# Seven stages of a decoder kernel in one block instead of seven, with the engines passing from stage to stage on the predecessor's last residual

## The chip, the cores and the metric

One core of a Trainium2 chip runs the whole program. The metric is the device time of one execution in microseconds (us), the median of several. The core has five engines with an instruction stream each: TensorE (PE), VectorE (DVE), ScalarE (ACT), GpSimd (POOL) and SyncE (SP), which here only issues transfers and handles semaphores. They order their work by semaphores alone.

## What is computed

Two decoder layers over `x` of 64 sequences, 128 positions and 128 channels, all float32 at the borders. Layer 0 has a causal self-attention with 16 heads, normalised queries and keys and a soft cap of 50; a cross-attention of 16 heads to a context of 77 positions, gated by an input and masked; and a gated feed-forward whose activations and weights are rounded to a 4-bit grid. Layer 1 has a self-attention with rotated queries and keys, a decoder block with a cross-attention to the same context, and a mixture of 8 experts with 2 chosen per token. Cut to its skeleton:

```
x = x + L0_attention(norm(x))
x = x + L0_cross(norm(x), ctx, gate, mask)
x = x + L0_ffn(norm(x))
x = x + L1_attention(norm(x))
x = x + L1_cross(norm(x), ctx)
x = x + moe(norm(x))
```

Every line needs only the residual `x` of the line above.

## The kernel before

`x` lies in SBUF for the whole run (`x_resident`, 128 partitions by 64 x 128 floats). The program is seven stages one after the other: `prepare` (weights are loaded, turned and folded), `l0_attention` (prefix a0), `l0_cross` (x0), `l0_ffn` (f0), `l1_attention` (a1), `l1_cross` (x1) and `moe` (m). A stage goes over all 64 sequences in quads of four (`moe` in groups of eight), software-pipelined: a few quads written out, a loop, a few quads written out. Within a stage each engine has a hand-written order, and semaphores count quads. Almost all of them are compared with loop variables that begin at 1, so they have to stand at 1 when the stage begins: these are the `counted` ones.

Each stage has a Block of its own, which gives each engine a piece of code that it jumps into and out of. All engines meet at the end of a Block (its cost is booked on the line of the `with`: L849, L298, L1112, L1560, L1961, L2225, L2838). Between two Blocks stand `end_pass` of the old stage and `start_pass` of the new one:

```
def start_pass(self):
    for k, sem in enumerate(self.counted):
        (self.nc.vector, self.nc.scalar, self.nc.gpsimd, self.nc.tensor, self.nc.sync)[k % 5].sem_inc(sem, 1)   # L70
    self.nc.all_engine_barrier()                                                                              # L71
def end_pass(self):
    self.nc.all_engine_barrier()                                                                              # L76
    self.nc.clear_and_free_semaphores(self.pass_sems)                                                         # L77
    self.nc.all_engine_barrier()                                                                              # L78
```

So between the last instruction of a stage and the first of the next lie four meetings of all engines, one clearing of a range of semaphores (by POOL, L77), and the increments that set the counted ones to 1, dealt out to the five engines in turn (L70). The last instruction of a stage is an addition to the residual on DVE (L408, L1503, L1913, L2184, L2774, L3211); DVE waits for its semaphore `x_out` before it leaves the Block.

SP issues the loads of a stage at the head of its Block: in x0 the context (L1151), four masks (L1156) and the gates (L1160) of each quad, two quads ahead; in f0 the expert weights for `moe` (L1600 to L1602); in x1 the context again (L2266). In `moe` it stores the result as it becomes ready (L2882), and the program ends when all stores have landed.

The first steps of a stage are short and serial. In x0: DVE takes statistics of the first quad (L1453), POOL makes shift and scale of them (L1423 to L1430), ACT normalises (L1341); beside this PE turns the first context (L1184), and ACT copies it (L1311) ahead of its normalising. In x1: DVE blanks a tile (L2806), then statistics (L2696), POOL (L2624 to L2633), ACT (L2533), and PE turns the context (L2280), which ACT copies (L2503) ahead of the normalising.

## Time and profile before

| | us |
|---|---|
| median of 3 runs | 2293.03 (2291.23 to 2293.17) |
| span of the profiled execution | 2295.1 |
| last arithmetic instruction (DVE L3211) begins | 2289.49 |

The page of the profiled execution gives its span and no other time of its own; the span stands 2.1 us above the median. PE is busy for 79% of the span, DVE 75%, ACT 65%, POOL 53%. The rows further down give starts in us from the beginning of the span. A bracket behind an instruction tells how long its engine had sat idle and what released it. Names ending in q are the engine's queue: semaphore, branch and DMA-issuing instructions, which are not counted as busy.

### The profile page before, as it was taken

To read this page: it belongs to the slowest core of one execution; us is meant where nothing else is said; L and a number is where in the kernel's file an instruction comes from. 1 tells how busy PE (TensorE), PEld (TensorE's weight loads), DVE (VectorE), ACT (ScalarE), POOL (GpSimd) and SP (SyncE) were. 2 spreads that over 40 slices of the span, in tenths; PEclk is the share of its full clock that TensorE was granted. 3 is DMA by queue.
4 is the path that set the end of the run, shared out by engine and by line. 5 is a ranking of instruction groups with operands and counts; after the bars stand their busy time and mean duration, and the time that the engine had idled before them with its cause. 6 is when DMAs were issued, how large, how long until landed. Compare 5 with 4: busy or idle time off the path is not lost. (4 is left out here: it accounts for less than half of the span.)

```text
span 2295.1 us, 51130 instructions
## 1 busy us (share of the span) xinstructions
PE 1817.0 (79%) x16165; PEld 1329.8 (58%) x16174; DVE 1722.4 (75%) x4051; ACT 1494.8 (65%) x2635; POOL 1210.7 (53%) x1170
## 2 busy tenths in 40 slices
PE   2777777699999953444478579999968999999998
PEld 2565665366666641222246457777745777777776
DVE  4899997488888859999867458888846665666653
ACT  1788888477777745555468567787725666666665
POOL 2566666388888856878768358888840000000000
PEclk8799999699999975555589789999989999999999
DMA  5000000111101020000000000000000000000000
GB/s 144 1 1 0 0 0 2 31 24 33 22 22 33 15 85 27 0 0 0 1 1 0 12 7 9 5 8 5 1 1 1 10 9 7 3 9 9 9 9 10
DMA packets 63116, 32.46 MB, mean 14 GB/s; under 512 B 27737, under 2 KB 59569, under 8 KB 63025
## 3 DMA queue, kind: packets, MB, share of 16 engines
q1 hardware_dynamic: 60576, 30.42, 4.9%
q10 hardware_dynamic: 2448, 0.90, 0.2%
q8 instruction: 47, 0.77, 0.1%
q14 instruction: 45, 0.36, 0.1%
HBM read 27.12 MB, written 4.19 MB: 14 GB/s over the span
## 5 line engine op out<-in xcount | busy, mean ns | idle before, releaser
L3188 DVE SCALAR_TENSOR_TENSOR m_z<-psum,bias_col,m_hb 128x304 f32<-128x304 f32 x256 | 135.0, 532 | 145.1 <-ACT m_hb L3033 137.9
L182 POOL TENSOR_SCALAR mln_ve<-mln_mv 128x4 f32<-128x4 f32 x16 | 3.8, 236 | 432.2 <-DVE mln_mv L160 432.2
L3033 ACT ACTIVATE m_hb<-psum,bias_col 128x304 f32<-128x304 f32 x256 | 131.3, 513 | 140.3 <-PE psum L2929 137.4
L2932 PE MATMUL psum<-m_xt,w_gate 128*128 128x304 f32 x512 | 174.3, 422 | 7.6 <-DVE m_z L3188 7.2
L1412 POOL TENSOR_TENSOR x_gated<-x_score,x_gate 128x1232 f32<-128x1232 f32 x64 | 168.5, 2633 | 13.5 <-ACT x_score L1347 10.5
L2929 PE MATMUL psum<-m_xt,w_fc 128*128 128x304 f32 x512 | 174.2, 422 | 0.6 <-ACT m_xt L3025 0.6
L2941 PE MATMUL psum<-m_hid,w_proj 128*128 128x304 f32 x512 | 170.2, 419 | 0.0
L1354 ACT COPY x_pT<-psum 77x512 f32<-77x512 f32 x256 | 136.2, 582 | 46.1 <-PE psum L1225 44.5
L470 POOL TENSOR_SCALAR_AFFINE_SELECT a_prob<-a_prob 128x1024 f32<-128x1024 f32 x128 | 137.5, 1096 | 53.9 <-ACT a_prob L515 53.1
L1419 POOL TENSOR_TENSOR x_gated<-x_gated,x_rden 128x1232 f32<-128x1232 f32 x64 | 143.8, 2247 | 36.1 <-DVE x_rden L1498 31.1
L509 ACT ACTIVATE a_prob<-psum 128x1024 f32<-128x1024 f32 x128 | 129.6, 1030 | 45.4 <-PE psum L619 25.1
L1225 PE MATMUL psum<-const,x_gated 128*77 128x128 f32 x1024 | 140.4, 281 | 4.1 <-ACT x_pT L1354 2.1
L1225 PEld LDWEIGHTS psum<-const,x_gated 128*77 128x77 f32 x1024 | 117.5, 151 | 39.4 <-issue 21.0
L515 ACT ACTIVATE a_prob<-a_prob 128x1024 f32<-128x1024 f32 x128 | 134.6, 1069 | 0.1
L2932 PEld LDWEIGHTS psum<-m_xt,w_gate 128*128 128x128 f32 x512 | 96.0, 190 | 46.6 <-DVE m_z L3188 14.8
L3040 ACT ACTIVATE m_hid<-m_z 128x304 f32<-128x304 f32 x256 | 114.8, 449 | 9.3 <-DVE m_z L3188 8.6
L2941 PEld LDWEIGHTS psum<-m_hid,w_proj 128*128 128x128 f32 x512 | 96.7, 190 | 32.6
L1620 PE MATMUL psum<-wq,f_xqT 128*128 128x512 bf16 x64 | 37.8, 590 | 93.8 <-DVE f_h L1848 67.5
L1480 DVE TENSOR_REDUCE x_mx<-psum 128x16 f32<-128x1232 f32 x64 | 91.8, 1434 | 23.4 <-PE psum L1213 22.7
L2929 PEld LDWEIGHTS psum<-m_xt,w_fc 128*128 128x128 f32 x512 | 90.1, 190 | 22.7 <-ACT m_xt L3025 1.0
L1492 DVE TENSOR_REDUCE x_den<-x_score 128x16 f32<-128x1232 f32 x64 | 91.3, 1427 | 15.8 <-ACT x_score L1347 15.8
L1486 DVE TENSOR_TENSOR x_score<-psum,x_mx 128x1232 f32<-128x1232 f32 x64 | 92.1, 1438 | 5.0 <-DVE x_mx L1480 1.1
(407 smaller groups left out, 5569.8 us busy)
## 6 DMA issues: line engine op xcount, KB each, us to landing
x_ctx<-in_ctx_dram SPq DMA_DIRECT2D x32, 154.0 KB
x_mask<-in_mask_BxSxS_ik_dram SPq DMA_DIRECT2D x64, 77.0 KB, 2.6
x_resident<-in_x_dram SPq DMA_DIRECT2D x8, 512.0 KB, 7.0
out_dram<-x_resident SPq DMA_DIRECT2D x8, 512.0 KB, 3.2
x_gate<-in_fside_BxSxS_dram SPq DMA_DIRECT2D x16, 154.0 KB, 2.5
w_fc<-in_L_ffn_w_c_fc_dram SPq DMA_DIRECT2D x1, 2048.0 KB, 9.2
w_gate<-in_L_ffn_w_gate_dram SPq DMA_DIRECT2D x1, 2048.0 KB, 14.2
const<-in_const_dram SPq DMA_DIRECT2D x1, 607.0 KB, 6.5
```

The lines of the kernel that those rows point to most:

```text
L470: pool.affine_select(out=v, in_=v, compare_op=ALU.is_ge, fill=0.0, base=0, pattern=[[0, 8], [1, P]], channel_multiplier=-1).then_inc(sem[" ...
L509: act.activation(prob[:, m % RING, :], psum[:, b0:b0 + 2, :].rearrange("p g t -> p (g t)"), ACT.Tanh, scale=S_SCALE).then_inc(sem["tanh"], UH)
L515: act.activation(v, v, ACT.Exp, scale=CAP).then_inc(sem["p"], UH)
L1225: ins = pe.transpose(psum[0:NCTX, TURN + j % 2, g * P:(g + 1) * P], gated[:, n % 2, at:at + NCTX], core.ident)
L1354: act.copy(pT[0:NCTX, n % 2, j, :], psum[0:NCTX, TURN + j % 2, :]).then_inc(sem["pT"], 1)
L1412: pool.tensor_tensor(heads(gated[:, n % 2, :]), heads(score[:, n, :]), bc(gate[q.s][:, n, :], 1, H), ALU.mult).then_inc(sem["gated"], UB)
L1419: pool.tensor_tensor(g, g, bc(rden[:, n % 2, :], 2, NCTX), ALU.mult).then_inc(sem["weighted"], UB)
L2929: pe.matmul(psum[:, 2 + k % 2, 0:N * K], core.w_fc[:, e, f * P:(f + 1) * P], rhs, start=True, stop=True).then_inc(sem["h_ps"], PER_STEP)
L2932: pe.matmul(psum[:, 4 + k % 2, 0:N * K], core.w_gate[:, e, f * P:(f + 1) * P], rhs, start=True, stop=True).then_inc(sem["g_ps"], PER_STEP)
L2941: ins = pe.matmul(psum[:, 6 + e % 2, 0:N * K], core.w_proj[:, e, f, :], hid[:, k % 4, :], start=(f == 0), stop=(f == NF - 1))
L3033: act.activation(hb[:, k % 2, :], psum[:, 2 + k % 2, 0:N * K], ACT.Identity, bias=bias[:, fcb + k:fcb + k + 1]).then_inc(sem["h"], PER_STEP)
L3188: dve.scalar_tensor_tensor(out=z[:, k % 2, :], in0=psum[:, 4 + k % 2, 0:N * K], scalar=bias[:, gb + k:gb + k + 1], in1=hb[:, k % 2, :], op ...
```

## The change

All seven stages stand in one Block. A stage becomes an object (`Stage`) with one function per engine, and each engine runs `prep, a0, x0, f0, a1, x1, m` straight through. The arithmetic and its order within a stage are unchanged on every engine, and the DMA issues stand in the same order on SP.

In place of the meetings, an engine enters a stage with one or two semaphore instructions: it waits for the last residual of the stage before (`over`; after `prepare`, for the last results of ACT, POOL and DVE), waits that the stage's semaphores have been opened, and reports itself in `entered`. Stages use two sets of semaphores in turn, `even` and `odd`. SP alone does the resetting: when all four other engines have entered stage n, it clears the set of stage n-1, and puts the counted ones of stage n+1 to 1. Only those of a0 are put to 1 by PE, at the very start. SP's own DMA issues of a stage come after its `follow` of that stage: those of x0 after the clearing of a0's semaphores and 43 increments (42 of f0's counted ones, the first having been merged into the clearing, and `opened`), those of x1 after 38 (37 of m's and `opened`). SP counts 31 for `x0`, 32 for `a1` and 62 for `x1` at other seams, with no load that its first quad needs behind them. The clearing at the very end (`end_pass` of `moe`) is gone.

```diff
+class Stage:
+    def begin(self, engine):
+        for sem in self.from_one:
+            engine.sem_inc(sem, 1)
+        engine.sem_inc(self.core.opened, 1)
+    def enter(self, engine):
+        self.before.over(engine)
+        engine.wait_ge(self.core.opened, self.place)
+        engine.sem_inc(self.core.entered, 1)
+    def over(self, engine):
+        engine.wait_ge(self.x_out, 1 + UNIT * (self.core.n_batch // QUAD))
+    def follow(self, sp, after):
+        sp.wait_ge(self.core.entered, 4 * self.place)
+        sp.sem_clear(range(self.before.every[0].num, self.before.every[-1].num + 1))
+        if after:
+            after.begin(sp)
...
-    core.end_pass()
...
-        core.start_pass()
-        block = ctx.enter_context(nc.Block())
-        @block.vector
-        def _(dve):
+    def vector(dve):
+        stage.enter(dve)
...
+    def over(engine):
+        engine.wait_ge(sem["done"], 3)
+        engine.wait_ge(sem["bo"], 18)
+        engine.wait_ge(sem["folded"], 1)
...
+        block = ctx.enter_context(nc.Block())
+        @block.tensor
+        def _(pe):
+            a0.begin(pe)
+            for stage in (prep, a0, x0, f0, a1, x1, m):
+                stage.tensor(pe)
...
+        @block.sync
+        def _(sp):
+            prep.sync(sp)
+            a0.follow(sp, x0)
+            x0.follow(sp, f0)
+            x0.sync(sp)
+            f0.follow(sp, a1)
+            f0.sync(sp)
+            a1.follow(sp, x1)
+            x1.follow(sp, m)
+            x1.sync(sp)
+            m.follow(sp, None)
+            m.sync(sp)
```

The order on SP from the loads of `x` to the first loads of x0, before. What stands in brackets are the semaphores that an instruction waits for; plain waits and increments have no row of their own.

```order
L914 DMA x_resident<-in_x_dram 128x8x128 x8
L849 UNCONDITIONAL_BRANCH
L1144 UNCONDITIONAL_BRANCH [waits barrier_Pool_Activation_PE_DVE_SP_release]
L1151 DMA x0_ctx0<-in_ctx_1024_dram 77x4x128
L1156 DMA x0_mask0<-in_mask_BxSxS2_ik1_dram 64x4x77 x4
L1160 DMA x0_gate0<-in_fside_BxSxS2_0_dram 128x4x77
```

The same place on SP, in the changed kernel:

```order
L942 DMA x_resident<-in_x_dram 128x8x128 x8
L114 ISA [waits entered] x2
L1177 DMA x0_ctx0<-in_ctx_1024_dram 77x4x128
L1182 DMA x0_mask0<-in_mask_BxSxS2_ik1_dram 64x4x77 x4
L1186 DMA x0_gate0<-in_fside_BxSxS2_0_dram 128x4x77
```

The two jumps and the meetings are gone; two clearings by SP (L114), each waiting for `entered`, have come ahead of the loads, with the increments of x0's set between them and those of f0's set behind the second.

The order on DVE from the end of a0 to the beginning of x0, before:

```order
L375 TENSOR_TENSOR a0_y1<-psum,a0_rden1 128x128
L408 TENSOR_TENSOR x_resident<-x_resident,psum 128x512
L298 UNCONDITIONAL_BRANCH
L1447 UNCONDITIONAL_BRANCH
L1453 BN_STATS x0_stats0<-x_resident 128x6 x4
L1456 MEMSET x0_spare 128x1
L1458 BN_AGGR x0_mv0<-x0_stats0 128x2 x4
L1538 MEMSET x0_v0 128x2560
L1465 TENSOR_SCALAR x0_neg0<-x0_mask0 128x616
```

The same place on DVE, in the changed kernel:

```order
L405 TENSOR_TENSOR a0_y1<-psum,a0_rden1 128x128
L438 TENSOR_TENSOR x_resident<-x_resident,psum 128x512
L1479 BN_STATS x0_stats0<-x_resident 128x6 x4
L1482 MEMSET x0_spare 128x1
L1484 BN_AGGR x0_mv0<-x0_stats0 128x2 x4
L1564 MEMSET x0_v0 128x2560
L1491 TENSOR_SCALAR x0_neg0<-x0_mask0 128x616
```

The first statistics of x0 follow directly on the last residual of a0; the arithmetic rows are the same.

## Rows read from the trace of the kernel before

**Rows 1.** The page's head: span, and the reads of instructions from memory, its part 3

```profile
span 2295.1 us, 51130 instructions
...
q8 instruction: 47, 0.77, 0.1%
q14 instruction: 45, 0.36, 0.1%
```

**Rows 2.** Timeline at the seams: start us, duration us, instruction, [idle before, releaser]

```profile
36.65 0.28 POOL L935 CAST bvo_rows<-su_bo_rest 1x128 bf16<-1x128 f32 x1
39.85 0.87 DVE L258 BATCH_NORM_STATS2 a0ln_stats<-x_resident 128x6 f32<-128x128 f32 x4 [4.27 <-PEq L71]
...
420.27 0.38 SPq L1151 DMA_DIRECT2D x_ctx<-in_ctx_dram  x1
420.32 0.87 DVE L1453 BATCH_NORM_STATS2 x_stats<-x_resident 128x6 f32<-128x128 f32 x4 [2.73 <-PEq L71]
...
845.43 0.30 DVE L1948 COPY psum<-b_s_down 128x128 f32<-128x128 f32 x1 [3.09 <-PEq L71]
...
1155.11 0.87 DVE L2139 BATCH_NORM_STATS2 a_stats<-x_resident 128x6 f32<-128x128 f32 x4 [2.80 <-PEq L71]
...
1304.49 11.83 SPq L2266 DMA_DIRECT2D x_ctx<-in_ctx_dram  x4
1304.88 1.34 DVE L2806 MEMSET x_v<- 128x1536 f32 x1 [3.98 <-PEq L71]
...
1710.58 0.87 DVE L155 BATCH_NORM_STATS2 mln_stats<-x_resident 128x6 f32<-128x128 f32 x4 [3.18 <-PEq L71]
```

**Rows 3.** Lines L298, L71, L70 at the a0 seam: min/median/max ns, first to last start us

```profile
L298 DVEq COMPARE_BRANCH  x1: 47/47/47, 417.6 to 417.6; - x1
L298 SPq EVENT_SEMAPHORE  x1: 17/17/17, 418.0 to 418.0; - x1
...
L71 DVEq EVENT_SEMAPHORE  x1: 21/21/21, 420.2 to 420.2; - x1
...
L70 SPq EVENT_SEMAPHORE  x6: 17/17/17, 419.0 to 419.3; - x6
```

**Rows 4.** Line L77, the range clearings on POOL, of the whole run

```profile
L77 POOLq EVENT_SEMAPHORE_RANGE_CLEAR  x7: 178/244/391, 37.8 to 2294.5; - x7
```

**Rows 5.** Line L70 at the seam into x1

```profile
L70 SPq EVENT_SEMAPHORE  x12: 17/17/17, 1302.3 to 1303.4; - x12
```

**Rows 6.** Timeline of the first steps of x0

```profile
422.84 0.78 PE L1184 MATMUL psum<-const,x_ctx 77*128 77x77 f32 x4 [6.05 <-DMA x_ctx<-in_ctx_dram]
...
423.45 0.20 POOL L1430 TENSOR_TENSOR x_shift<-x_lower,x_rstd 128x4 f32<-128x4 f32 x1
...
423.72 0.42 ACT L1311 COPY x_ctxT<-psum 128x308 f32<-128x308 f32 x1 [8.13 <-PE psum L1184]
424.03 1.65 ACT L1341 ACTIVATE x_xn<-x_resident,x_shift,x_rstd 128x128 f32<-128x128 f32 x4
...
425.44 0.72 DVE L1465 TENSOR_SCALAR x_neg<-x_mask 128x616 f16<-128x616 int32 x1 [1.16 <-DMA x_mask<-in_mask_BxSxS_ik_dram]
```

**Rows 7.** Timeline of the first steps of x1

```profile
1307.16 0.77 PE L2280 MATMUL psum<-const,x_ctx 77*128 77x77 f32 x4 [7.04 <-DMA x_ctx<-in_ctx_dram]
...
1308.03 0.42 ACT L2503 COPY x_ctxT<-psum 128x308 f32<-128x308 f32 x1 [11.57 <-PE psum L2280]
...
1309.40 0.20 POOL L2633 TENSOR_TENSOR x_shift<-x_lower,x_rstd 128x4 f32<-128x4 f32 x1
1309.64 1.65 ACT L2533 ACTIVATE x_z<-x_resident,x_shift,x_rstd 128x128 f32<-128x128 f32 x4 [1.20 <-POOL x_shift L2633]
```

**Rows 8.** Lines L2838 and L78 at the end of the program

```profile
L2838 SPq EVENT_SEMAPHORE  x1: 17/17/17, 2294.0 to 2294.0; - x1
...
L78 SPq EVENT_SEMAPHORE  x1: 17/17/17, 2295.0 to 2295.0; - x1
```

**Rows 9.** Stretch from x1's end into m: start:end, length, busy PE, PEld, DVE, ACT, POOL, granted clock

```profile
1705.30:1732.70 27.40, 10.50 (x35) 7.20 (x35) 13.52 (x74) 2.41 (x5) 4.00 (x7) 0.50 0.00 0
```

More of the change, by code:

```diff
@@ L32 @@
 FAR_UNIT = 32768.0
+N_EVEN, N_ODD = 48, 76
 def bc(ap, axis, n):
@@ L1544, in l0_cross @@
-    core.end_pass()
-def l0_ffn(core, psum, inp):
+    stage = Stage(core, "x0", 2, before)
+    sem = sems(stage, "xn xnT_ps xnT q_ps qT ctxT_ps ctxT kT_ps kexp v_ps v neg s_ps max sub exp sum rden gated "
+                           "weighted pT_ps pT pv_ps yT o_ps x_out stats mean ve rstd shift",
+               "ctx_in0 ctx_in1 gate_in0 gate_in1 mask_in0 mask_in1 blank")
+    sb = lambda n, shape, dt=F32: core.sb(f"x0_{n}", shape, dt)
+    pair = lambda n, shape, dt=F32: [sb(f"{n}{s}", shape, dt) for s in range(2)]
@@ new lines, in l0_ffn @@
+    stage = Stage(core, "f0", 3, before)
+    sem = sems(stage, "stats mean ve rstd shift xn xmax x_inv xa xabs xsum xqn xclip xq xqT_ps xqT gate_ps up_ps silu "
+                           "h0 h1 h2 h3 hmax0 hmax1 h_inv ha0 ha1 habs hsum hqn0 hqn1 hclip hq0 hq1 hqT_ps0 hqT_ps1 hqT "
+                           "down_ps0 down_ps1 down_ps2 down_ps3 x_out", "gs")
+    chain = Chain(stage, "chain", UNIT)
+    stats = [core.sb(f"f0_stats{s}", [P, QUAD, 6]) for s in range(2)]
+    mv = [core.sb(f"f0_mv{s}", [P, QUAD, 2]) for s in range(2)]
@@ new lines, in l0_ffn @@
+    ve, lower, rstd, shift = ([core.sb(f"f0_{n}{s}", [P, QUAD]) for s in range(2)] for n in ("ve", "lower", "rstd", "shift"))
+    spare = core.sb("f0_spare", [P, 1])
+    xn = core.sb("f0_xn", [P, QUAD * C])
+    xa = core.sb("f0_xa", [P, QUAD * C])
+    xqn = core.sb("f0_xqn", [P, QUAD * C], BF16)
+    xq = core.sb("f0_xq", [P, QUAD * C], BF16)
+    xqT = core.sb("f0_xqT", [P, QUAD * P], BF16)
+    silu = core.sb("f0_silu", [P, 2, FF])
+    h = core.sb("f0_h", [P, QUAD * FF])
+    ha = core.sb("f0_ha", [P, 2, HALF_H])
@@ L2209, in l1_attention @@
-    core.end_pass()
-def l1_cross(core, psum, inp):
+    stage = Stage(core, "a1", 4, before)
+    sem = sems(stage, "stats mean ve rstd shift xn_lo xn_hi xnT_ps xnT z0_ps z1_ps z2_ps z3_ps z0 z1 z2 z3 sin_k sin_q "
+                           "rot_k rot_q vp_ps vp w_ps abs exp ln w masked o_ps x_plus x_out")
+    sb = lambda n, shape, dt=F32: core.sb(f"a1_{n}", shape, dt)
+    pair = lambda n, shape, dt=F32: [sb(f"{n}{s}", shape, dt) for s in range(2)]
+    stats, mv = pair("stats", [P, QUAD, 6]), pair("mv", [P, QUAD, 2])
@@ L2817, in l1_cross @@
-    core.end_pass()
-def moe(core, psum, inp, out):
+    stage = Stage(core, "x1", 5, before)
+    sem = sems(stage, "ctxT_ps ctxT kT_ps kexp v_ps v tT_ps tT u1_ps z1T_ps z1T q_ps qT s_ps max sub exp sum rden "
[3 rows of a table added]
+    sb = lambda n, shape, dt=F32: core.sb(f"x1_{n}", shape, dt)
+    pair = lambda n, shape, dt=F32: [sb(f"{n}{s}", shape, dt) for s in range(2)]
+    stats = [pair(f"stats{k}_", [P, QUAD, 6]) for k in range(4)]
+    mv = [pair(f"mv{k}_", [P, QUAD, 2]) for k in range(4)]
+    ve, rstd, lower, shift = ([pair(f"{n}{k}_", [P, QUAD]) for k in range(4)] for n in ("ve", "rstd", "lower", "shift"))
@@ L2830, in moe @@
+    stage.sync, stage.tensor, stage.scalar, stage.gpsimd, stage.vector = sync, tensor, scalar, gpsimd, vector
+    stage.x_out = sem["x_out"]
+    return stage
+def moe(core, psum, before, inp, out):
     nc = core.nc
```

4956 lines of the change are left out of this document (2463 added, 2493 removed), and 6 rows, old and new, of the table sem.

## The prediction

> **What bounds the kernel now.** Read the page's head first [rows 1]: one span of 2295.1 us, with PE and DVE busy for three quarters of it each. No engine is the bound of the whole, and the order inside a stage isn't touched, so shares of busy time say nothing about this change. What it touches are the seams between stages. So the next view is the timeline around each seam, where the reader is to look for two things: when the last result of the old stage was there, and when the first instruction of the new one began [rows 2]. The idle time in the bracket of DVE's first instruction is that distance wherever DVE also did the last one. It is 2.73 us into x0, 3.09 into f0, 2.80 into a1, 3.98 into x1 and 3.18 into m. Into a0 the last result is POOL's, which ends at 36.65 + 0.28 = 36.93, and DVE begins at 39.85: 2.92 us. The six distances sum to 18.7 us in which no engine computes. All are on the path, as every stage begins with DVE's work on a residual that the old stage wrote last. Then the lines of one seam [rows 3]: DVE sees the residual at 417.6 (the residual itself ended at 420.32 - 2.73 = 417.59), the first meeting is over at 418.0, and the fourth at 420.2. Last, the first steps of x0 and x1, to see which of two arms ends last there: DVE, POOL, ACT on the residual, or SP's load, PE's turning, ACT's copy [rows 6, 7].
>
> **The change, seam by seam.** What goes is the time between a residual and the fourth meeting's end. What comes is one semaphore instruction on the entering engine. Its price: DVE sees the residual within 0.1 us [rows 3], and from the end of a meeting at 420.2 to its first instruction at 420.32 it takes 0.1 [rows 2, 3]. I take 0.15 us in all for an entry; its bounds are 0.1 and 0.4 (a whole meeting with two hops, 417.6 to 418.0). The wait for `opened` costs nothing: for stage n it was set a whole stage earlier by SP, hundreds of us ahead; for a0 it is set by PE at the start, where PE has nothing to do before its first loads land.
>
> - Into a0: 2.92 - 0.15 = 2.8 us won. DVE's first quad of `x` has long landed by then, and SP isn't in it.
> - Into f0: 3.09 - 0.15 = 2.9 us. SP's loads are the expert weights, needed only in m, over 800 us later. SP's 32 increments and clearing are hidden behind f0's work.
> - Into a1: 2.80 - 0.15 = 2.65 us. There is no load, and SP's 62 increments run beside the stage.
> - Into m: 3.18 - 0.15 = 3.0 us. SP has only stores to do.
> - At the end one clearing and two meetings go: the Block's own meeting releases SP at 2294.0, `end_pass` at 2295.0 [rows 8]. That is 1.0 us.
>
> **The two seams with a load.** In x0 and x1 SP's first load stands behind SP's private resetting. That is the added wait: behind SP's wait for `entered` are queued a clearing, 43 or 38 increments and then the context, the masks and the gates.
>
> Into x0: the four engines have reported at 417.6 + 0.15 = 417.75. The clearing took 0.18 to 0.39 us on POOL [rows 4]; SP's own isn't in the trace, and I take 0.25, so 418.0. An increment on SP took (419.3 - 419.0) / 5 = 0.06 us [rows 3]. 43 of them are 2.6 us, so the context is issued at 420.6, against 420.27 before [rows 2]: 0.3 us later than before, though the stage is entered 2.6 us earlier. Which arm ends last? Before, POOL's shift was ready at 423.45 + 0.20 = 423.65, and the context reached PE at 422.84 and ACT at 423.72, with ACT normalising right behind it at 424.03 [rows 6]. The arm of the load was already the last, by a little. DVE too waited for SP, for the first masks, at 425.44. So with the residual's arm 2.6 us earlier and the load's 0.3 us later, x0 follows the load: 0.3 us lost instead of 2.6 won.
>
> Into x1: residual at 1304.88 - 3.98 = 1300.90, reports at 1301.05, cleared at 1301.3, 38 increments of 0.06 are 2.3, so the context is issued at 1303.6 against 1304.49: 0.9 us earlier. Here the arm of the residual was the last: POOL's shift at 1309.40 + 0.20 = 1309.60, ACT at 1309.64, while ACT's copy of the context at 1308.03 had been waiting for nothing but PE [rows 7]. Now the residual's arm comes 3.98 - 0.15 = 3.8 us earlier, to 1305.8, and the context's copy at 1308.03 - 0.9 = 1307.1. ACT, which does the copy first, can normalise 0.3 us behind its start, as in x0 (423.72 to 424.03): 1307.45 against 1309.64, 2.2 us won.
>
> **Sum.** 2.8 - 0.3 + 2.9 + 2.65 + 2.2 + 3.0 + 1.0 = 14.3 us. The profiled span would go from 2295.1 to 2280.8. The median was 2.1 us below that span; I carry the same difference over: 2293.0 - 14.3 = 2278.7 us.
>
> **Rivals.**
>
> *SP pays more for its increments.* At the seam into x1, 12 increments took SP 1302.3 to 1303.4, so 0.1 us each, with a pause among them [rows 5]. At 0.1 us the 43 take 4.3 and x0's context is issued at 422.3, 2.0 us later than before. The 38 take 3.8, the context of x1 is issued at 1305.1, 0.6 later, its copy at 1308.65, and ACT normalises at 1308.95, 0.7 us won. The sum is 14.3 - 1.7 - 1.5 = 11.1, so 2281.9 us. For it: the row. Against it: in those rows the other four engines increment at the same time, and SP had just jumped into new code; in the changed kernel it is alone, in straight code.
> The Trainium skill ("Runtime: NRT & Kernel Launch", Instruction fetch mechanics) says that code is read ahead in sequence, mostly hidden, and that a taken branch to code not yet there stalls the engine. By that rule the pause [rows 5] belongs to the jump and goes with it, which gives the forecast's 0.06 and 2278.7; without the rule it is the 0.1 of this rival and 2281.9.
>
> *The load's arm has slack that I don't see.* If what follows in x0 and x1 waits for the residual's arm and not for ACT's normalising, x0 wins 2.6 in place of losing 0.3, and x1 3.8 in place of 2.2: 14.3 + 2.9 + 1.6 = 18.8, so 2274.2 us. Against it: ACT and DVE both stand on SP's loads in x0 [rows 6].
>
> *The granted clock.* From the end of x1 into m the clock stood at 0.50, its lower level of 1.2 GHz, for 27.4 us in which PE was busy 10.5 [rows 9]; it had fallen while PE sat idle around the seam. PE's idle time there gets 3 us shorter. If all of that stretch ran at the upper level, at most half of the 10.5 would go, 5 us, and the sum would be 19.3: 2273.7. Since PE stays idle for most of that stretch's head anyway, I give it little. If instead the steps of the clock fall less well on the shifted work, one or two us come back.
>
> *The change doesn't gain what it says* because the fourth meeting's end was late for another reason. Each piece of the seam into x0 is seen in the rows between 417.6 and 420.2, and nothing else stands there, so this would have to be a wait that the profile books nowhere. It gives 2293.
>
> *Slower than before: the loops read their code again.* One Block moves every loop to another place in its engine's code. If a loop body that lay within what an engine holds now lies across one piece more, each turn reads a piece again and waits for it. The profile has 47 and 45 reads in the whole run [rows 1]. Its price is about the pause of [rows 5]: 12 increments in 1.1 us in place of 0.7, so 0.4 us. From 14.3 / 0.4 = 36 such pauses on the path the gain is gone, and from about 48 the kernel is measurably slower; with 60 it would stand at 2293.0 - 14.3 + 24 = 2302.7 us. The loops of the six stages have some 40 turns in all and five engines, so it takes most of them to do it. Against it: every loop has few instructions more or fewer than before, and moved by little.
>
> **How the numbers follow.** About 0.2% (4.6 us) is what a measurement of this kernel can tell from no change. Chances: the forecast 2278.7, with its own spread of 2276.5 to 2281, 0.55; dearer increments, 2281.9, 0.18; slack on the load's arm, 2274.2, 0.08; a better clock, down to 2273.7, 0.08; a worse clock or entries at 0.4 us in place of 0.15 (6 x 0.25 = 1.5 us), 2281 to 2284, 0.06; no gain 0.03; the loops 0.02. Only the last two lie above 2288.4, so faster is 0.95, same 0.03, slower 0.02. The range from 2274.5 to 2283.5 holds the forecast's own spread, the dearer increments and most of what lies between, and leaves out less than 0.2.
>
> **What would show it.** DVE's idle time ahead of its first instruction should be 0.1 to 0.2 us at the seams into x0, f0, a1, x1 and m. SP's 43 increments should be one row of about 2.6 us from first to last, the context of x0 issued some 3.0 us behind a0's last residual and that of x1 some 2.7 behind a1's. PE's wait for the first context and ACT's copy behind it should head x0; in x1 ACT's normalising should begin directly behind its copy and no longer wait for POOL's shift. The span should end about 0.3 us behind the last store's landing. The prediction is wrong if stages other than x0 and x1 keep more than 0.5 us at their seam, if the length of a stage from first instruction to last residual changes by more than 1 us elsewhere than in x0 and x1, or if the reads of code rise much above 92.

## The result, and the profile after

| us | before | after |
|---|---|---|
| median of 4 runs each | 2293.1 (2291.23 to 2296.3) | 2278.64 (2274.95 to 2284.03) |
| span of the profiled execution | 2295.1 | 2273.1 |
| time of that same execution | not given | 2274.95 |

The ratio is 0.9931, with a 95% interval of 0.9914 to 0.9948: 14.5 us less by the medians, between 12 and 20 by the interval. The profiled executions lie 22 us apart. That is more than the medians do, and what the difference consists of is the first question for the experiments. One part of it can be told at once. The changed kernel's execution took 1.9 us more than its span. If before's did about the same, it was one of some 2297 us, above its median, while the one of after is the lowest of its four.

The page's head and its reads of code, answering to [rows 1]: the program has 256 instructions fewer, and its queue q8 reads code 47 times as before, q14 42 times in place of 45.

```profile
span 2273.1 us, 50874 instructions
...
q14 instruction: 42, 0.34, 0.1%
```

The timeline of the changed kernel at its seams, answering to [rows 2], [rows 6] and [rows 7]: start us, duration us, engine, line, instruction, and in the bracket the idle time before it and its releaser.

```profile
38.34 0.28 POOL L962 CAST bvo_rows<-su_bo_rest 1x128 bf16<-1x128 f32 x1
38.75 0.97 DVE L291 BATCH_NORM_STATS2 a0ln_stats<-x_resident 128x6 f32<-128x128 f32 x4 [1.47 <-POOL bvo_rows L962]
...
414.57 0.69 DVE L438 TENSOR_TENSOR x_resident<-x_resident,psum 128x512 f32<-128x512 f32 x1 [3.42 <-PE psum L686]
415.45 0.87 DVE L1479 BATCH_NORM_STATS2 x_stats<-x_resident 128x6 f32<-128x128 f32 x4 [0.19 <-DVE x_resident L438]
...
418.53 0.38 SPq L1177 DMA_DIRECT2D x_ctx<-in_ctx_dram  x1
418.59 0.20 POOL L1456 TENSOR_TENSOR x_shift<-x_lower,x_rstd 128x4 f32<-128x4 f32 x1
...
421.06 0.78 PE L1210 MATMUL psum<-const,x_ctx 77*128 77x77 f32 x4 [6.59 <-DMA x_ctx<-in_ctx_dram]
...
421.93 0.41 ACT L1337 COPY x_ctxT<-psum 128x308 f32<-128x308 f32 x1 [9.38 <-PE psum L1210]
422.24 1.65 ACT L1367 ACTIVATE x_xn<-x_resident,x_shift,x_rstd 128x128 f32<-128x128 f32 x4
...
423.87 0.48 DVE L1491 TENSOR_SCALAR x_neg<-x_mask 128x616 f16<-128x616 int32 x1 [4.45 <-DMA x_mask<-in_mask_BxSxS_ik_dram]
...
833.39 0.29 DVE L1971 COPY psum<-b_s_down 128x128 f32<-128x128 f32 x1 [0.19 <-DVE x_resident L1529]
...
1140.40 0.87 DVE L2160 BATCH_NORM_STATS2 a_stats<-x_resident 128x6 f32<-128x128 f32 x4 [0.19 <-DVE x_resident L1936]
...
1284.76 0.69 DVE L2205 TENSOR_TENSOR x_resident<-x_resident,psum 128x512 f32<-128x512 f32 x1 [2.99 <-PE psum L2043]
1285.99 1.34 DVE L2824 MEMSET x_v<- 128x1536 f32 x1 [0.54 <-DVE x_resident L2205]
...
1288.33 3.68 SPq L2284 DMA_DIRECT2D x_ctx<-in_ctx_dram  x3
...
1290.50 0.20 POOL L2651 TENSOR_TENSOR x_shift<-x_lower,x_rstd 128x4 f32<-128x4 f32 x1
...
1291.77 0.41 ACT L2521 COPY x_ctxT<-psum 128x308 f32<-128x308 f32 x1 [10.77 <-PE psum L2298]
1292.08 0.88 ACT L2551 ACTIVATE x_z<-x_resident,x_shift,x_rstd 128x128 f32<-128x128 f32 x2
...
1689.06 0.87 DVE L188 BATCH_NORM_STATS2 mln_stats<-x_resident 128x6 f32<-128x128 f32 x4 [0.19 <-DVE x_resident L2792]
...
2268.51 0.69 DVE L3226 TENSOR_TENSOR x_resident<-x_resident,psum 128x512 f32<-128x512 f32 x1 [4.04 <-PE psum L3011]
```

Read DVE's brackets first: 0.19 us into x0, f0, a1 and m, where [rows 2] have 2.73, 3.09, 2.80 and 3.18. Into a0 DVE starts 38.75 - (38.34 + 0.28) = 0.13 us behind POOL (0.12 before rounding). Into x1 it is 0.54, as a short pause stands there.

Then x0. Its statistics begin at once, but the context is issued only at 418.53, 3.27 us behind the residual's end at 415.26. Before it was 420.27 - 417.59 = 2.68. PE turns the context at 421.06, ACT copies it at 421.93 and normalises 0.31 later, though POOL's shift has been ready since 418.79. The load's arm is the last by three microseconds, where it had been the last by a few tenths.

In x1 ACT's normalising now stands directly behind its copy, 6.63 us behind a1's last residual (1285.45), where before it was 1309.64 - 1300.91 = 8.73. POOL's shift, ready at 1290.70, no longer counts.

SP's own work ahead of the loads of x0, by line (L98 the increments, L114 the clearings) and by three stretches of time: duration ns min/median/max, first and last start us. It answers to [rows 3] and [rows 4].

```profile
L98 SPq EVENT_SEMAPHORE  x43: 17/17/17, 415.5 to 418.5; - x43
...
L98 SPq EVENT_SEMAPHORE  x9: 17/17/17, 415.5 to 416.0; - x9
...
L98 SPq EVENT_SEMAPHORE  x34: 17/17/17, 416.5 to 418.5; - x34
...
L114 SPq EVENT_SEMAPHORE_RANGE_CLEAR  x6: 76/86/132, 38.8 to 1689.0; - x6
```

An increment takes (418.45 - 416.50) / 33 = 0.059 us, and the clearing 0.08 to 0.13. Between the ninth and the tenth increment stands one pause of 0.4 us. In x1's 38 increments a pause of nearly the same length stands behind the 25th, from 1287.1 to 1287.5.

The same distances at every seam, from the last residual (for a0: POOL's last result) to the first step that bounds the new stage:

| seam, and the step | before | after | won | forecast |
|---|---|---|---|---|
| a0, first statistics | 2.92 | 0.12 | 2.80 | 2.8 |
| x0, ACT normalises | 6.44 | 6.97 | -0.53 | -0.3 |
| f0, DVE's first | 3.09 | 0.19 | 2.90 | 2.9 |
| a1, first statistics | 2.80 | 0.19 | 2.61 | 2.65 |
| x1, ACT normalises | 8.73 | 6.63 | 2.10 | 2.2 |
| m, first statistics | 3.18 | 0.19 | 2.99 | 3.0 |
| end, last residual to the span's end | 4.91 | 3.89 | 1.02 | 1.0 |
| sum | | | 13.9 | 14.3 |

So the seams account for 13.9 us, near the 14.5 of the medians. Over four traces of each kernel, which come below, it is 13.7, with -0.6 for x0 and 2.0 for x1. They leave 8 of the 22 us between the two traces. Those lie inside the stages, whose arithmetic is the same. Two readings stood: that they are the difference between two single executions, or that one block changes something in the stages too, say in the steps of the granted clock.

### The profile page after: what moved, and what is told of

Read it like the earlier page. It is cut to its first block and busy times, and to the rows that moved or that the text cites. A ratio compares the mean times of both kernels' runs of the same rounds, so it can differ in the third digit from the quotient of the medians.

```text
span 2273.1 us, 50874 instructions
## 1 busy us (share of the span) xinstructions
PE 1814.5 (80%) x16174; PEld 1326.1 (58%) x16174; DVE 1719.4 (76%) x4051; ACT 1493.4 (66%) x2635; POOL 1211.0 (53%) x1170
## 5 line engine op out<-in xcount | busy, mean ns | idle before, releaser
L1438 POOL TENSOR_TENSOR x_gated<-x_score,x_gate 128x1232 f32<-128x1232 f32 x64 | 168.8, 2638 | 13.1 <-ACT x_score L1373 11.3
L3055 ACT ACTIVATE m_hid<-m_z 128x304 f32<-128x304 f32 x256 | 114.8, 449 | 10.3 <-DVE m_z L3203 10.2
```

The lines of the kernel that those rows point to most:

```text
L1438: pool.tensor_tensor(heads(gated[:, n % 2, :]), heads(score[:, n, :]), bc(gate[q.s][:, n, :], 1, H), ALU.mult).then_inc(sem["gated"], UB)
```

## The experiments

All were timed beside runs of the kernel before on the same chip. Its median there was 2296.64 us in the first group (the changed kernel once more, the meetings alone, twice as many increments, the loads first), 2295.24 in the second (the kernel before once more, statistics first, a meeting on entering, a clock kept up) and 2295.12 in the third (both kernels a third and a fourth time). Each group ran on another chip.

### The changed kernel and the kernel before, once more

Neither has an edit.

> The changed kernel once more, unaltered. Two questions. First, the seams: if they cost what the first trace shows, DVE's idle time ahead of its first instruction is again 0.19 us into x0, f0, a1 and m and 0.54 into x1, the first context of x0 is issued 3.3 us behind a0's last residual and that of x1 2.9 behind a1's, and the seams account for 13.8 us. Second, the other 8 us by which the first profiled execution was shorter (2273.1 against 2295.1): theory one, they are how TensorE's granted clock happened to step in that one execution, so this trace has other lengths of prepare, a0 and x0 (by 1 to 5 us each) at the same seams, and the median stays near 2293 - 14 = 2279; theory two, they belong to the change (for example the cover of x0 by a0), then x0 is again 4 us shorter from first instruction to last residual and the median nearer 2271.

> The kernel before, unaltered, for a further trace of it. In four traces with one Block the last quad of x0 was 3.7 to 4.4 us shorter than in the first trace of before, and the granted clock there stood at its upper level but for at most 3.4 us, against 14 us at the lower level in that trace. Theory one, chance: the clock's steps fall on x0's last quad as they happen to in each execution, so this trace has them otherwise and x0 is 418 to 420 us long. Theory two: they follow from the kernel, so x0 is again 422 us long with the fall some 14 us before its end. The seams are as in the first trace in either case: DVE idle 2.73, 3.09, 2.80, 3.98 and 3.18 us.

Measured: the changed kernel 2279.03 us (2276.65 to 2283.88), ratio 0.9928 (0.991 to 0.9946); the kernel before 2294.98 (2289.89 to 2297.91), ratio 1.0 (0.9988 to 1.0011). The first comparison is confirmed. The distances at all seams come back within 0.2 us in both. The lengths of the stages do not. From the first instruction of a stage to the end of its last residual (a0: from its first statistics; `prepare`: up to POOL's last result, less the first 0.8 us of the span), in us and each within 0.1, with the third and fourth traces from below:

| | prepare | a0 | x0 | f0 | a1 | x1 | m |
|---|---|---|---|---|---|---|---|
| before | 36.1 | 377.7 | 422.0 | 306.9 | 145.8 | 402.5 | 579.6 |
| before again | 34.5 | 376.9 | 417.5 | 306.9 | 146.4 | 401.2 | 580.3 |
| before, third | 36.1 | 382.7 | 416.4 | 306.9 | 145.0 | 403.2 | 580.2 |
| before, fourth | 34.3 | 377.1 | 421.9 | 306.9 | 145.9 | 402.5 | 579.7 |
| after | 37.8 | 376.5 | 417.8 | 306.8 | 145.1 | 402.9 | 580.2 |
| after again | 36.4 | 380.1 | 419.5 | 306.8 | 145.8 | 403.7 | 579.3 |
| after, third | 35.9 | 377.2 | 419.6 | 306.8 | 145.7 | 403.5 | 580.1 |
| after, fourth | 36.9 | 376.7 | 419.6 | 306.9 | 145.8 | 403.8 | 580.1 |

x0 is the case in point. The first pair of traces had it 4.3 us shorter after the change, although its first normalising came 3.1 us later behind its first instruction; the second trace of the kernel before has it as short, with all its meetings in place. Where the 4.5 us between the two traces of before lie is seen in the last 14 us of x0. First in the trace used for the prediction: start:end, length, busy PE, PEld, DVE, ACT, POOL, granted clock; below it the last residual, with DVE's wait for it.

```profile
828.30:842.30 14.00, 11.82 (x110) 9.33 (x108) 0.65 (x1) 4.08 (x7) 2.30 (x2) 0.50 0.01 2
...
841.65 0.69 DVE L1503 TENSOR_TENSOR x_resident<-x_resident,psum 128x512 f32<-128x512 f32 x1 [15.93 <-PE psum L1249]
```

The same place in the second trace of the same kernel:

```profile
821.20:835.20 14.00, 9.06 (x153) 7.25 (x145) 2.35 (x3) 5.69 (x11) 6.65 (x3) 1.00 0.01 2
...
834.54 0.69 DVE L1503 TENSOR_TENSOR x_resident<-x_resident,psum 128x512 f32<-128x512 f32 x1 [11.57 <-PE psum L1249]
```

And in the changed kernel:

```profile
819.20:833.20 14.00, 10.02 (x136) 7.91 (x125) 1.79 (x3) 5.21 (x10) 6.07 (x3) 0.88 0.01 2
...
832.51 0.69 DVE L1529 TENSOR_TENSOR x_resident<-x_resident,psum 128x512 f32<-128x512 f32 x1 [12.11 <-PE psum L1275]
```

Once the clock stood at 0.50, its lower level of 1.2 GHz, through all of these 14 us, and once at 1.00, its upper of 2.4 GHz. At the lower PE gets through 110 matmuls in them and at the upper through 153, and DVE waits 4.4 us longer for the last product.

The other difference is in the first quad. Its residual in x0 is ready 65.5 us behind a0's last one in the first trace of the changed kernel, 67.8 in the second. In the first, PE's clock rose once and stayed up (start:end, length, busy PE, PEld, DVE, ACT, POOL, clock, 45 to 49 us behind a0's last residual):

```profile
460.60:464.00 3.40, 3.35 (x56) 2.52 (x54) 3.31 (x3) 2.56 (x6) 3.40 (x2) 1.00 0.00 0
```

In the second it fell once more at the same place, and PE did 25 matmuls where it had done 56:

```profile
462.80:466.20 3.40, 3.40 (x25) 2.27 (x28) 2.54 (x4) 1.13 (x3) 2.25 (x1) 0.51 0.02 5
```

So one program at one place meets either level of the clock from one execution to the next. But the long last quad had by then shown itself in two traces of kernels with meetings (the other is that of the meetings alone, further down) and in none of the seven traces of one block, those of the kernels below among them. That is why both kernels ran twice more.

### Both kernels a third and a fourth time

> The kernel before, unaltered. Question for this and the three that go with it: the seams give 13.9 us, but x0 after the seam has come out shorter in the changed kernel than the seams explain. Two places vary: the first quad of x0 (its residual 68.0 to 68.5 us behind a0's last residual in three traces of before; 65.5, 67.8 and 68.7 in three of one block with the loads late) and the last quad (17.8, 21.5 and 22.2 us in before, 17.9 to 18.5 in all seven traces of one block). Theory one (scatter of single executions): either kernel meets either value; here the last quad takes 17.8 to 22 us and the first residual comes at 65 to 69. Theory two (the shifted work meets the clock's steps better in one block): the first residual at 68.0 to 68.5 and the last quad at 21.5 us or more. Median by both: 2293 to 2297 us, ratio 1.000 within 0.002.

> The changed kernel, unaltered. Theory one: the first residual of x0 at 65 to 69 us behind a0's last, the last quad at 17.9 to 22 us, and over the pooled runs of this group a median 13.9 us below before, within 2 us. Theory two: the last quad at 18.5 us or less, the first residual mostly near 65.5, and a pooled median 16 to 19 us below before.

> The kernel before once more, same question. Theory one: at least one of these two new traces of before has a last quad of x0 of under 19 us, or a first residual under 67. Theory two: neither has.

> The changed kernel once more. Theory one: at least one of the two new traces of it has the last quad of x0 above 20 us or the first residual above 67. Theory two: last quad under 19 us in both, so nine of nine traces of one block against at most one of five of before.

Measured, before: 2295.5 us (2290.05 to 2301.19, ratio 1.0002, 0.9991 to 1.0013) and 2295.56 (2292.17 to 2300.25, ratio 0.9999, 0.9987 to 1.0011). Changed: 2280.11 (2276.78 to 2283.81, ratio 0.9943, 0.993 to 0.9956) and 2282.43 (2277.67 to 2284.9, ratio 0.9948, 0.9935 to 0.9961). The two stand 15.0 and 12.7 us under their 2295.12. The ten runs of the changed kernel taken together have a median of 2281.2, which is 13.9 us under: that is what theory one gave, where theory two asked for 16 to 19.

The x0 of these traces, in us: the first residual behind a0's last one, and the time from the last residual but one to the last.

| | first residual | last quad |
|---|---|---|
| before | 68.5 | 22.2 |
| before again | 68.3 | 17.8 |
| before, third | 67.4 | 17.8 |
| before, fourth | 68.4 | 22.1 |
| after | 65.5 | 18.4 |
| after again | 67.8 | 17.9 |
| after, third | 67.9 | 17.9 |
| after, fourth | 67.8 | 18.0 |

The last 14 us of x0 in the third trace of before, all at the upper level:

```profile
827.72:841.72 14.00, 9.03 (x153) 7.22 (x145) 2.34 (x3) 5.66 (x11) 6.62 (x3) 1.00 0.01 2
```

and in the fourth, all at the lower:

```profile
825.78:839.78 14.00, 11.78 (x110) 9.31 (x108) 0.69 (x1) 4.08 (x7) 2.28 (x2) 0.50 0.01 2
```

The third trace of before has a short last quad, and both new ones of the changed kernel have the later first residual, at 67.9 and 67.8. So the 65.5 of the first trace, on which 3 of the 8 us rest, was one execution's luck, and the short last quad needs no change of the kernel. Theory two, that one block places the work better for the clock as a rule, is not borne out by the times: their differences of 14.5, 17.6, 15.0 and 12.7 us (the last two against the same runs of before) lie around the 13.9 of the seams. One remnant can't be dismissed. The long last quad has come in three of five traces with meetings and in none of nine of one block; were that a rule, it would be worth some 2 us in the mean. The clock fell at this place in three of the nine as well, to 0.50 for 3.4 us, and their last quad took 18.4 or 18.5 us; in the three long ones it stood at 0.50 for 10.2 to 14.2 us.

### The meetings alone, taken from the kernel before

One meeting goes at each of the six seams, and the `end_pass` behind `moe`.

```diff
 def end_pass(self):
-    self.nc.all_engine_barrier()
     self.nc.clear_and_free_semaphores(self.pass_sems)
     self.nc.all_engine_barrier()
...
-    core.end_pass()
```

> The kernel before with one of its four meetings per seam taken away (the first of end_pass, which repeats the one at the end of the Block), and no clearing and meeting after the last stage. If each meeting costs what stands between its releases in the trace of before, 0.33 us, DVE's idle time at each of six seams falls by 0.33 and the end by 1.0 us: 3.0 us in all, 2290. If an engine's wait at the seam is only moved on to the next meeting, the six seams keep their length and 1.0 us goes: 2292.

Measured: 2299.43 us (2294.07 to 2305.06), ratio 1.0013 (0.9998 to 1.0028): not faster, so both expected times, 2290 and 2292, were missed. Yet its trace shows the gain where it was expected. The seam into x0, from DVE's side:

```profile
422.16 0.69 DVE L407 TENSOR_TENSOR x_resident<-x_resident,psum 128x512 f32<-128x512 f32 x1 [2.71 <-PE psum L655]
425.28 0.87 DVE L1452 BATCH_NORM_STATS2 x_stats<-x_resident 128x6 f32<-128x128 f32 x4 [2.43 <-PEq L71]
```

2.43 in place of 2.73. Over the six seams the distances sum to 16.6 us against 18.7, which is 0.34 for a meeting, and the end is 1.0 shorter: 3.0 us together. In this trace they were eaten by `prepare` (38.7 us against 36.1) and a0 (380.9 against 377.7), into which the edit adds nothing. So the meeting that was taken out cost a third of a microsecond. If the other three cost as much, which wasn't tried, they make 1.4 of a seam's 3 us; the rest was clearing, increments and the branches. Of the increments those of PE weigh most: at the seam into x0 the trace of before has its six start 0.15 us apart, from 419.13 to 419.88, where SP had begun its sixth by 419.32, and the fourth meeting released DVE at 420.21. That the median didn't follow shows how coarse these comparisons are. The interval allows a gain of 0.5 us at the most, where 3.0 are seen in the trace. Why the ten runs came out that much higher isn't settled.

### Twice as many increments ahead of x0's loads

```diff
             x0.follow(sp, f0)
+            for _ in range(43):
+                sp.sem_inc(core.spare, 1)
             x0.sync(sp)
```

> The changed kernel with 43 more increments of a spare semaphore on SP between the resetting and the first load of x0 alone. If the load's arm is the last in x0, its context is issued 43 x 0.06 = 2.5 us later (5.8 us behind the residual), ACT's first normalising at 9.5 us in place of 7.0, and the kernel is 2.5 us slower, about 2281. If the arm has slack it is less or nothing, 2278.7. If increments in straight code pause again (one pause of 0.4 us in 43 so far), it is 2.9 us.

Measured: 2282.78 us (2279.54 to 2285.74), ratio 0.9938 (0.9917 to 0.9959), 3.7 above the unaltered changed kernel of the same group. The timeline of its x0:

```profile
426.00 0.38 SPq L1177 DMA_DIRECT2D x_ctx<-in_ctx_dram  x1
...
429.41 0.42 ACT L1337 COPY x_ctxT<-psum 128x308 f32<-128x308 f32 x1 [11.20 <-PE psum L1210]
429.73 0.88 ACT L1367 ACTIVATE x_xn<-x_resident,x_shift,x_rstd 128x128 f32<-128x128 f32 x2
```

The residual ended at 420.22, so the context is issued 5.78 us behind it, in place of 3.27, and ACT normalises at 9.51 in place of 6.97. Each added increment costs 2.51 / 43 = 0.058 us, and all of it reaches ACT. This fixes two things: what holds x0's first quad is SP's increments, and their price is 0.06, not 0.1. The 3.7 us of the medians are more than the 2.5 that the increments explain, but the two intervals overlap.

The added increments show a third thing. They put all that SP does later 43 instructions further on in its code, and the pauses didn't go along. x1's 38 increments now run without one, so its context is issued 2.48 us behind a1's last residual in place of 2.88. A pause has come instead into a1's 62, which had none in the changed kernel (a1's first 45 increments and its other 17, then x1's 38):

```profile
L98 SPq EVENT_SEMAPHORE  x45: 17/17/17, 1150.8 to 1153.4; - x45
...
L98 SPq EVENT_SEMAPHORE  x17: 17/17/17, 1153.8 to 1154.8; - x17
...
L98 SPq EVENT_SEMAPHORE  x38: 17/17/17, 1296.6 to 1298.8; - x38
```

In the changed kernel the pause stood behind the 25th of x1's increments. Between the old place and the new one lie 17 increments, one clearing and 25 increments: 43 instructions, just as many as were put in. So the pause stands at a place in SP's code and is no property of the increments. From 0.6 to 0.9 us behind the end of each of these pauses, those of x0 and x1 in the changed kernel too, a read of 8 KB of code (q14) starts in the trace. That the two belong together is likely by this, but not shown.

### The loads first

SP issues the loads of the first two quads of x0 and of x1 as soon as the stage is entered, and resets behind them (the last piece of the diff stands in the loop over quads of both `sync` functions).

```diff
-            x0.follow(sp, f0)
-            x0.sync(sp)
+            sp.wait_ge(core.entered, 4 * x0.place)
+            x0.sync(sp, lambda: x0.follow(sp, f0))
...
-            x1.follow(sp, m)
-            x1.sync(sp)
+            sp.wait_ge(core.entered, 4 * x1.place)
+            x1.sync(sp, lambda: x1.follow(sp, m))
...
+            if t == 2:
+                meanwhile()
```

> The changed kernel, but SP issues the first two quads' loads of x0 and of x1 as soon as the four engines have entered, and does the clearing and the 43 or 38 increments behind them. If the load's arm behind SP's resetting ends last in both stages (the forecast), ACT's first normalising comes 3.0 us sooner behind a0's last residual (4.0 instead of 7.0 us) and 1.3 us sooner behind a1's (5.3 instead of 6.6, now bound by DVE's blanking and statistics), in all 4.3 us less than the changed kernel, about 2274.5. If the stages wait for the residual's arm, nothing changes: 2278.7. If the later first work only moves slack, ACT's normalising moves but the stage ends as late as before.

Measured: 2275.19 us (2271.08 to 2279.04), ratio 0.9913 (0.9895 to 0.9931), 3.8 below the changed kernel of the same group. The timeline of its x0, whose residual arrived at 416.98:

```profile
417.09 0.38 SPq L1179 DMA_DIRECT2D x_ctx<-in_ctx_dram  x1
...
420.29 0.20 POOL L1458 TENSOR_TENSOR x_shift<-x_lower,x_rstd 128x4 f32<-128x4 f32 x1
...
420.57 0.41 ACT L1339 COPY x_ctxT<-psum 128x308 f32<-128x308 f32 x1 [6.53 <-PE psum L1212]
420.89 1.26 ACT L1369 ACTIVATE x_xn<-x_resident,x_shift,x_rstd 128x128 f32<-128x128 f32 x3
...
1289.07 0.20 POOL L2655 TENSOR_TENSOR x_shift<-x_lower,x_rstd 128x4 f32<-128x4 f32 x1
1289.30 1.65 ACT L2555 ACTIVATE x_z<-x_resident,x_shift,x_rstd 128x128 f32<-128x128 f32 x4 [1.26 <-POOL x_shift L2655]
```

ACT normalises 3.91 us behind the residual, where it was 6.97. In x1 it is 5.28 (residual 1284.02) where it was 6.63. That is 3.1 + 1.35 = 4.4 us, and the two arms of x0 now end together (shift at 420.49, context at 420.57). In x1 the bracket names POOL's shift: the arm of the residual is the last again, as it was before the change. The 3.8 us of the medians can't carry this alone, as the two intervals overlap.

How far does the gain reach? From a0's last residual to its own, x0 takes 414.9 us here, 417.9 to 419.8 in the four traces of the changed kernel and 423.3 with twice as many increments. There the wait for the load goes through to the end of the stage. x1 takes 403.9 us from a1's last residual, where the changed kernel took 403.4 to 404.3, so its 1.35 us aren't seen at its end. Its first residual is earlier, at 87.0 us in place of 88.1 to 88.9, but at 114 us the clock falls to 0.50 for 3.4 us, and the third residual comes at 133.6, where it came at 133.1 to 133.9.

### Statistics first as well

On top of the loads first, DVE takes the first statistics of x1 ahead of blanking a tile, and those of f0 ahead of copying two scales.

```diff
-        dve.memset(v[0][:], 0.0).then_inc(sem["blank"], 1)
-        dve.wait_ge(sem["blank"], 1)
-
         first = Quad(1, 0)
         input_statistics(first)
+        dve.memset(v[0][:], 0.0).then_inc(sem["blank"], 1)
+        dve.wait_ge(sem["blank"], 1)
...
+            if isinstance(q.at, int) and q.at == 1:
+                dve.tensor_copy(gs[:, 0:NH], s_down.broadcast_to([P, NH])).then_inc(sem["gs"], 1)
+                dve.tensor_copy(gs[:, NH:], s_in.broadcast_to([P, NX])).then_inc(sem["gs"], 1)
+                dve.wait_ge(sem["gs"], 2)
```

> The kernel with the first loads ahead of SP's resetting, and in x1 DVE's blanking moved behind the first quad's statistics, in f0 DVE's two copies of scales moved behind its first statistics. If the residual's arm is now the last in x1 (5.3 us from residual to ACT's normalising, 1.35 of them the blanking), normalising comes 1.3 us sooner, at 4.0, now level with the load's arm. In f0 the first statistics come 0.4 us sooner. Together 1.7 us less than loads_first; against the changed kernel 6.0 us less, about 2273. If x1's blanking was covered, f0's 0.4 alone is won.

Measured: 2273.70 us (2271.42 to 2277.8), ratio 0.9908 (0.9893 to 0.9924). The timeline of its x1, residual at 1288.07:

```profile
1288.26 0.87 DVE L2719 BATCH_NORM_STATS2 x_stats<-x_resident 128x6 f32<-128x128 f32 x4 [0.19 <-DVE x_resident L2208]
...
1289.81 1.34 DVE L2831 MEMSET x_v<- 128x1536 f32 x1 [0.27 <-issue]
...
1291.89 1.65 ACT L2556 ACTIVATE x_z<-x_resident,x_shift,x_rstd 128x128 f32<-128x128 f32 x4
```

Here ACT normalises at 3.82 in place of 5.28, and f0's first normalising stands 3.55 us behind the residual where it stood at 3.98 in the changed kernel. Together 1.9 us by the traces. From residual to residual x1 takes 400.8 us in place of 403.9, but in this trace the fall of the clock at 114 us is missing as well, so one trace doesn't tell how much of that is the order's. The median is the lowest of all kernels here, 1.5 below the loads first, which ran in another group; that is too little to be told from it by these intervals. Both are clearly below the kernel before.

### A meeting on entering

```diff
         engine.sem_inc(self.core.entered, 1)
+        engine.wait_ge(self.core.entered, 4 * self.place)
```

> The changed kernel, in which every engine, having reported itself entered, also waits until all four have: one meeting per seam is back, the clearing and the increments are not. If a seam's price is its number of hops between engines, DVE's idle time goes from 0.19 us to 0.3 to 0.5 at each seam, 1 to 2 us in all; at the two seams with a load, where SP's arm is the last, x0 keeps its length and x1 too. If a meeting as such is dear (0.5 us or more, as 2.7 us for four with clearing and increments would allow), it is 3 us or more.

Four engines, all but SP, count in `entered` and wait for the count. Measured: 2281.97 us (2280.58 to 2282.69), ratio 0.9944 (0.9925 to 0.9963). DVE at the seam into x0:

```profile
417.32 0.69 DVE L439 TENSOR_TENSOR x_resident<-x_resident,psum 128x512 f32<-128x512 f32 x1 [4.09 <-PE psum L687]
418.19 0.87 DVE L1480 BATCH_NORM_STATS2 x_stats<-x_resident 128x6 f32<-128x128 f32 x4 [0.18 <-DVE x_resident L439]
```

0.18 us, no more than without the meeting, and 0.19 against 0.12 into a0. So the expected price of some tenths per seam was wrong, and it says something on the old seam: what was dear there was hardly that engines waited for each other.
### A clock kept up ahead of x0

PE does four idle products of 128x512 between a0 and x0, on top of the loads first. They change nothing that is computed. Each of these float32 products makes two rows in the trace.

```diff
+                if stage is a0:
+                    for _ in range(4):
+                        pe.matmul(psum[:, 7, :], core.ident, core.x[:, 0:512], start=True, stop=True)
```

> The kernel with the first loads ahead of SP's resetting, and four idle float32 matmuls of 128x512 on TensorE between a0's last matmul and its entry into x0, with nobody reading the result. If the granted clock fell because TensorE sits idle across this seam, it stays at its upper level or comes back within some us, instead of standing at the lower one until 28 to 38 us into x0 as in all traces so far, and x0 is 2 to 4 us shorter than in loads_first (414.7). If it is x0's own first quad that is too thin, the stretch at the lower level stays as it is, and the kernel takes the time of loads_first, 2275, or up to 1 us more if the idle matmuls run past the context's landing.

Measured: 2275.09 us (2271.68 to 2283.54), ratio 0.9919 (0.9894 to 0.9944), the same as the loads first. The first 40 us behind the last residual of a0, with the idle products (start:end, length, busy PE, PEld, DVE, ACT, POOL, granted clock), and when they ran:

```profile
415.66:455.66 40.00, 28.52 (x152) 16.06 (x150) 23.57 (x44) 17.48 (x33) 19.16 (x18) 0.69 0.19 44
...
414.65 4.60 PE L3288 MATMUL psum<-x_resident,const 128*128 128x512 f32 x8
```

The same 40 us of the loads first, without them:

```profile
416.98:456.98 40.00, 26.78 (x144) 15.45 (x144) 23.26 (x46) 17.08 (x32) 18.51 (x18) 0.56 0.19 44
```

The granted clock of the stretch is 0.69 in place of 0.56. But x0 takes 417.7 us from its first instruction to its last residual, against 414.7 in the loads first. PE was still at its idle products until 419.25, and so it turned the context 3.4 us behind the residual in place of 2.7. Its first residual came 65.4 us behind a0's last one, against 62.4 there: the clock rose earlier, but fell three times more before it stayed up at 45.4 us, where in the loads first it rose once, at 35.5, and stayed. A gain at x0's start isn't seen, and a small one isn't excluded, given the 5 us that x0 varies by without an edit.

## Why the prediction was right, and where its steps were off

The forecast was 2278.7 and the median is 2278.64; so close is luck, since the changed kernel's own runs span 9 us and its other medians were 2279.03, 2280.11 and 2282.43. What counts are the terms, in the table above.

- **Entries at 0.15 us** hold: 0.12 into a0 and 0.19 into f0, a1 and m. The four terms for these seams gave 11.35 and measured 11.3. That a wait for a count costs so little even when four engines add to it was confirmed by the meeting on entering. Into x1 DVE's idle time was 0.54 where 0.1 to 0.2 had been foretold; as the load's arm ended last there, this wasn't on the path.
- **The end at 1.0** holds (1.02), and in the kernel before the last `end_pass` taken away shortened the end by as much (4.92 to 3.91).
- **x0 loses** holds in sign and mechanism: the load's arm is the last, and SP's increments set it. The size was -0.53, not -0.3. Two steps of that term were off in opposite directions: the clearing was taken at 0.25 and took 0.08, and the increments had a pause of 0.4 that the forecast had left out.
- **x1 wins 2.2** measured 2.1, and the arms changed places as told: ACT normalises behind its copy.
- **The rival of dearer increments** falls as a price (0.058 when 43 more are added), but half of its row [rows 5] was real. The pause that it contained does not belong to the jump alone. The Trainium skill ("Runtime: NRT & Kernel Launch", Instruction fetch mechanics) has code read ahead in sequence, mostly hidden, with the stall at a taken branch to code that isn't there. Here SP met a pause of 0.4 us among its increments in straight code. When 43 instructions were put in ahead, the pause of x1 moved by 43 instructions, so it hangs on the place in the code; that it is a read of code isn't shown. By the measured rows the rule gives the right price per increment and not the absence of a pause.
- **Slack on the load's arm** falls: with the loads ahead of the increments ACT normalises 3.1 us earlier in x0, and x0's end lies 3.1 to 4.9 us earlier behind a0's than in the four traces of the changed kernel. With 43 increments more it lies 3.5 to 5.4 later. For x1 the traces don't decide it.
- **No gain at all** falls, as the interval of the ratio ends at 0.9948.
- **Loops that read code again** falls: 89 reads in place of 92, and f0, a1 and m kept their lengths within 1 us.
- **The granted clock** is the step where the working was weakest. The stretch at the head of m, for which this rival was written, had a clock of 0.50 before and 0.52 after, so it gave nothing. But the clock did set most of the 8 us by which the two profiled executions differ beyond the seams: 4 in x0's last quad and 3 in its first. The prediction named as a sign of failure a stage outside x0 and x1 whose length changes by more than 1 us: `prepare` became 1.7 longer and a0 1.2 shorter. The repetitions showed that this sign was badly chosen, as in the four traces of before `prepare` goes from 34.3 to 36.1 and a0 from 376.9 to 382.7.
- **Span and median.** I carried before's 2.1 us from span to median over to the changed kernel. In every run here that has both, the span is 1.7 to 2.1 us below its own execution's time. So the gap of before was the height of one execution, some 4 us above the median, less these 2 us, and not a constant between the two quantities. Subtracting the sum from the median was right, for another reason than the one I gave.

What stays open is a remnant of 1 or 2 us. The four comparisons' differences of medians have a mean of 14.9 against the 13.9 of the seams, and each interval reaches 3 us or more to either side. And the steps by which the clock falls in x0's last quad in one execution and not in another weren't found.

## What to carry to other kernels

Where stages meet at a barrier, look for the last result that the next stage really needs and let each engine wait for that alone; price the seam as the distance from that result to the first instruction, and then follow both arms of the new stage, as the resetting that one engine takes over stands ahead of whatever that engine issues next. Put the first loads ahead of such housekeeping, and the statistics ahead of blanking: here these two reorderings brought ACT's first normalising 3.1 us forward in x0 and 2.8 in x1, on top of the 13.9. In x0 the end of the stage came forward as much, in x1 only in the trace with both. And before a difference inside a stage is explained from one pair of traces, trace the unaltered kernel twice.

## What the runs showed of the hardware

- A wait for a count that four engines share cost DVE at most 0.07 us (0.18 us from residual to first statistics into x0 with it and 0.19 without, 0.19 and 0.12 into a0), while a meeting by drain and relay cost 0.34.
- The same code at the same place, the last 14 us of x0 in the kernel before, ran in two traces with the clock granted at 0.50 throughout and in two at 1.00. This was worth 4.4 us on a stage of 420. Which of the two comes couldn't be told from the code.
- A run of 43 increments on SP, 0.059 us each, has one pause of 0.4 us in it, behind the ninth, and one of nearly the same length in the 38 of x1. With 43 instructions put in ahead, the latter moved by 43 instructions, into the increments of a1.
- A semaphore increment took 0.059 us on SP and 0.15 on PE, by the distance from one start to the next.
- DVE sat idle for 0.54 us ahead of the blanking of 128x1536 when it was the first instruction of x1, and for 0.19 when statistics were.
